# Moving one statistics step a stage earlier in an eight-image adaLN attention block

## The chip, the cores and the metric

One Trainium2 chip, one core. The metric is the device time of one execution in microseconds: 282.3 us is the median of three runs (281.98 to 282.66). The cases below call the engines TensorE (PE), VectorE (DVE), ScalarE (ACT), GpSimd (POOL), and the queue that issues the DMAs SyncE (SP).

## What is computed

Eight images x of 512 tokens by 256 channels go through an adaptive layer norm, an attention with a sparse mask, and a quantised linear layer, each with a gated residual:

```python
mod = (silu(c) @ wmod).reshape(8, 6, 1, 256);  sa, ca, ga, sb, cb, gb = ...   # ga, gb: sign kept, size at least 0.25
h = layernorm(x) * (1 + ca) + sa
q, k, v = h @ Wq.T + bq, h @ Wk.T + bk, h @ Wv.T + bv          # 16 heads of 16
scores = where(mask, q k^T, 0) / 4     # mask: j = i, i-1, i-2, i-4, ..., i-256
x = x + ga * (softmax(scores) @ v @ Wo.T + bo)
h = layernorm(x) * (1 + cb) + sb
x = x + gb * (dequant(quant_fp6_blocks_of_32(h)) @ dequant(quant(W)).T + bias)
```

Only ten offsets (0, 1, 2, 4, ..., 256) have a score of their own; all other positions share the score 0.

## The kernel before, in words

Channels lie on the partitions for q and k, tokens for v. VectorE makes the scores as ten products of q with a shifted k (`qk_product`, L1736). TensorE sums them per head (`head_sums`, L958, or L952 when the sum is split in pairs) and transposes them so that tokens lie on the partitions (`scores_by_token`, L984 and L989). ScalarE copies the sums to memory between these two steps (`copy_scores`, L1459 and L1461). The softmax is shared by VectorE (`softmax_max` L1815, differences L1819, `softmax_weights` L1832 to L1840) and ScalarE (`exps`, L1443 to L1453). VectorE then makes ten products of the weights with a shifted v (`pv_product`, L1869). GpSimd adds the products 1 to 7 into product 0 (`add`, L677). The products 1 to 7 lie in a ring of four buffers, so product n waits for the add of product n-4. The shifted copies of v are written and read by DMA (`spill_v`, `shift_v`). TensorE sums the rest while it transposes (`attention_transposes`, L901), and projects (`project`, L1010).

The image index b is a software pipeline, written out by hand: each engine has its own program, a list of steps in a fixed order, and semaphores hold the engines together. An engine does not go past a step that waits. The loop of iterations b = 0 to 5 does, in each iteration:

- the softmax and the value products of image b, and the q, k, v and score products of image b+1;
- the first layer norm of an image further ahead. `sums_before` (L1210) and `squares_before` (L1216 to L1223) on ScalarE give mean and variance of image b+3. `rstd_before` (L658, L660) on GpSimd turns the variance into 1/sqrt by a power of -1/2, and a product into the shift. `norm_before` (L1196) on ScalarE applies both. In the kernel before, norm_before(b+2) stands right after exps(b);
- the second half of the block for images behind: `take_x1` (L1239), `squares_after` (L1256 to L1264), `rstd_after` (L666, L668), `norm_after` (L1196), `modulate` (L385, L390), the block maxima and the quantisation on VectorE (L1745, L1765), the rounding to fp8 on ScalarE (`quantised`, L1439), the dequantisation on GpSimd (`dequantise_early`, L690), `xd_transposes` (L1031), `ffn` (L1089), `take_result` (L1425), `store`.

Both layer norms have 128x4 statistics, which already lie beside each other in shared 128x8 tiles (var, rstd, negmean, shift). Iterations 6 and 7 are written out after the loop, with their own orders. SyncE issues all DMAs in one list; a DMA whose condition is not met holds those behind it.

Of the kernel before, what the change touches and what calls it, by code (L numbers as in the profile page):

```python
# [5 lines left out]
ALU = mybir.AluOpType  # L6
# [20 lines left out]
def adaln_block(nc, x, wq, bq, wk, bk, wv, bv, wo, bo, wf, bf, cond, wmod, out):  # L27
# [41 lines left out]
    with ExitStack() as ctx:  # L69
# [236 lines left out]
        def rstd2_ready(b, half_=None):  # L306
            return s_rs2, NRS2 * upto_half(b, half_)
# [88 lines left out]
        def _(sp):  # L396
# [118 lines left out]
            for b in range(LAST - 1):  # L515
                if has(b + 3):
                    load_x(b + 3)
                if b > 0:
                    load_row_ga(b)
# [15 lines left out]
                if has(b - 2):  # L535
                    load_rows_mod(b - 1)
                if has(b - 3):
                    load_row_gb(b - 2)
# [9 lines left out]
            load_row_ga(LAST - 1)  # L548
# [31 lines left out]
        def _(pool):  # L580
# [80 lines left out]

            def rstd_after(b, half_=None):

                t, _, _ = halves(half_)
                pool.wait_ge(s_var2, upto_half(b, half_))
                nc.gpsimd.tensor_tensor(rstd2[:, t], var2[:, t], minus_half[:, t], ALU.pow).then_inc(s_rs2, 1)  # L666
                pool.wait_ge(s_rs2, NRS2 * upto_half(b, half_) - 1)
                nc.gpsimd.tensor_tensor(shift2[:, t], negmean2[:, t], rstd2[:, t], ALU.mult).then_inc(s_rs2, 1)  # L668
# [30 lines left out]
            for b in range(LAST - 1):  # L699
                if has(b - 2):  # L700
                    rstd_after(b - 2)
                if has(b - 3):
                    dequantise_early(b - 3)
                if b == 0:
                    rstd_before(2)
                add(b, 1)
                if has(b - 2):
                    modulate(pool, nc.gpsimd, b - 2)
                if has(b - 3):
                    gate_ffn(b - 3)  # L710
                add(b, 2)
                add(b, 3)
                add(b, 4)
                add(b, 5)
                if has(b + 3):
                    rstd_before(b + 3)
                else:
                    rstd_after(b - 1)
                add(b, 6)
                add(b, 7)  # L720
                gate_projection(b)
# [23 lines left out]
        def _(pe):  # L745
# [189 lines left out]
            def head_sums(b, which):  # L935

                by_pairs = which == 1 and 0 < b < 4
                pe.wait_ge(s_prod, NO * b + (SETS[which][1] if by_pairs else max(SETS[which])) + 1)
# [7 lines left out]
                if by_pairs:  # L946
                    for first in (0, 2):
                        pe.wait_ge(s_prod, NO * b + SETS[1][first + 1] + 1)
                        for c in range(NC):
                            for g in (first, first + 1):  # L950
                                n = SETS[1][g]
                                mm = nc.tensor.matmul(ps23[32 * g:32 * g + 32, 1, :], sel_sum[:, 1, c, :],  # L952
                                                      prod[:, n, c, :], start=False, stop=(c == NC - 1),
                                                      skip_group_check=True)
                elif which < 2:
# [21 lines left out]
            def scores_by_token(b):  # L977
                pe.wait_ge(s_s, 2 * b + (1 if b < LAST else 2))
# [6 lines left out]
                if b < LAST:  # L985
                    pe.wait_ge(s_s, 2 * b + 2)
# [198 lines left out]
        def _(act):  # L1185
# [295 lines left out]
            for b in range(LAST - 1):  # L1481
# [9 lines left out]
                elif ahead:  # L1491
                    norm_before(b + 2)
                if has(b - 2):
                    squares_after(b - 2)
                if has(b - 3):
                    quantised(b - 3)
# [6 lines left out]
                if has(b - 2):  # L1503
                    norm_after(b - 2)
# [25 lines left out]
                if not norm1:  # L1530
# [6 lines left out]
                if ahead:  # L1537
                    seed_q(b + 2)
                if not norm1:
# [439 lines left out]
```

## Time and profile before

| | us |
|---|---|
| median of three runs | 282.3 |
| the execution that was profiled | 282.66 |
| its span, first to last instruction | 280.8 |
| mean granted TensorE clock | 0.994 |
| VectorE busy | 254.6 |
| TensorE busy | 255.1 |
| ScalarE busy | 209.8 |
| GpSimd busy | 200.2 |

The stages can be told apart by the row of L1815 on VectorE (the maximum of the softmax), which runs once for each image: it starts at 59.40, 85.70, 113.17, 143.69, 174.56, 204.78 and 236.65 us for images 1 to 7. In the timelines a number in brackets is the time for which the engine was idle before a row, with what released it.

### The profile page before, as it was taken

The numbers are of one execution on the slowest core, as the hardware profiler recorded it, in microseconds if no ns is written. First come the engines' busy times: TensorE is split into PE (matmuls) and PEld (weight loads), VectorE is DVE, ScalarE is ACT, GpSimd is POOL, SyncE is SP. The second block draws the span as 40 slices with busy tenths as digits, with TensorE's granted clock in tenths as the row PEclk, the third lists the DMA queues.
The fourth block names the chain that finished last, engine by engine and source line by source line (L and its number), as shares of the span: only waits on it lengthen the run. The fifth ranks groups of instructions, "written<-read, shape, count | busy, mean of one in ns | idle before, by whom it ended". The sixth has DMA issues, their size and how long they took to land.

```text
span 280.8 us, 4383 instructions
## 1 busy us (share of the span) xinstructions
PE 255.1 (91%) x1356; PEld 161.7 (58%) x1356; DVE 254.6 (91%) x323; ACT 209.8 (75%) x564; POOL 200.2 (71%) x152
## 2 busy tenths in 40 slices
PE   6999996899999998988999899989998988997885
PEld 1754553258636742664558554774557755895664
DVE  3699799999999999999979996999979999999980
ACT  2377887876787995698969987998776676676753
POOL 6201439794976599989997899889999899935100
PEclk9999999999999999999999999999999899999999
DMA  7752986695784599247943597039822875640006
GB/s 222 189 197 76 321 282 198 215 348 187 217 289 150 164 281 295 74 162 244 341 144 96 195 362 247 16 90 368 261 94 84 265 222 178 218 145 14 0 3 224
DMA packets 54387, 53.90 MB, mean 192 GB/s; under 512 B 4095, under 2 KB 52813, under 8 KB 54365
## 3 DMA queue, kind: packets, MB, share of 16 engines
q1 hardware_dynamic: 54364, 53.63, 59.8%
q8 instruction: 11, 0.18, 0.2%
q14 instruction: 12, 0.09, 0.1%
HBM read 44.89 MB, written 8.72 MB: 191 GB/s over the span
## 4 chain that ended last, share of the span: by engine, by line
DVE 33%; PE 27%; ACT 16%; POOL 12%; issue 8%; DMA 2%; SPq 0%; DVEq 0%; POOLq 0%; ACTq 0%
POOL pv_buf L677 8%; DVE prod L1736 8%; DVE pv_buf L1869 6%; PE ps L1089 6%; PE ps L958 5%; ACT x_norm L1196 4%; DVE prod L1869 4%; DVE prod L1725 3%; PE ps L838 3%; PE ps L901 3%; PE ps L856 2%; DMA pv_buf<-in_L_wmod 2%; POOL x_norm L385 2%; ACT x L1239 2%; ACT ps L1342 1%
## 5 line engine op out<-in xcount | busy, mean ns | idle before, releaser
L677 POOL TENSOR_TENSOR pv_buf<-pv_buf 128x1024 f32<-128x1024 f32 x48 | 113.7, 2369 | 10.4 <-DVE pv_buf L1869 6.4
L1736 DVE TENSOR_TENSOR prod<-ps,kT 128x1024 f32<-128x1024 f32 (+4 forms) x70 | 75.0, 1106 | 0.0
L1869 DVE TENSOR_TENSOR pv_buf<-v_shift,ps 128x1024 f32<-128x1024 f32 x49 | 59.0, 1209 | 0.0
L856 PE MATMUL ps<-wT,h_cen 128*128 128x256 f32 x128 | 29.9, 379 | 0.0
L827 PE MATMUL ps<-hT,wT 128*128 128x512 f32 x64 | 29.6, 595 | 0.3 <-ACT hT L1285 0.2
L838 PE MATMUL ps<-hT,wT 128*128 128x512 f32 x64 | 29.4, 599 | 0.0
L1010 PE MATMUL ps<-wo_g,w_raw 128*128 128x256 f32 x112 | 28.1, 397 | 0.0
L856 PEld LDWEIGHTS ps<-wT,h_cen 128*128 128x128 f32 x128 | 23.9, 190 | 6.4 <-issue 3.8
L958 PE MATMUL ps<-prod,sel_sum 128*32 128x512 f32 x208 | 25.0, 598 | 0.6 <-DVE prod L1725 0.3
L1010 PEld LDWEIGHTS ps<-wo_g,w_raw 128*128 128x128 f32 x112 | 22.3, 199 | 4.0 <-issue 0.3
L658 POOL TENSOR_TENSOR rstd<-var,minus_half 128x4 f32<-128x4 f32 x8 | 8.1, 1015 | 22.2 <-ACT var L1223 21.0
L666 POOL TENSOR_TENSOR rstd<-var,minus_half 128x4 f32<-128x4 f32 (+1 forms) x9 | 9.0, 996 | 16.3 <-ACT var L1264 13.6
L838 PEld LDWEIGHTS ps<-hT,wT 128*128 128x128 f32 x64 | 11.7, 190 | 13.0 <-issue 12.4
L1089 PE MATMUL ps<-wf_g,w_raw 128*128 128x256 f32 x80 | 18.7, 379 | 0.0
L827 PEld LDWEIGHTS ps<-hT,wT 128*128 128x128 f32 x64 | 11.6, 190 | 10.5 <-issue 8.5
L1311 ACT ACTIVATE kT<-ps,bias_cols 128x512 f32<-128x512 f32 x16 | 10.9, 689 | 8.6 <-PE ps L827 8.6
L385 POOL TENSOR_TENSOR x_norm<-x_norm,rows_mod 128x1024 f32<-128x1024 f32 x6 | 14.2, 2366 | 3.9 <-ACT x_norm L1196 3.8
L1089 PEld LDWEIGHTS ps<-wf_g,w_raw 128*128 128x128 f32 x80 | 15.2, 190 | 2.3
L1196 ACT ACTIVATE x_norm<-x,shift,rstd 128x256 f32<-128x256 f32 x28 | 14.5, 596 | 2.6 <-POOL shift L668 2.6
L1196 ACT ACTIVATE x_norm<-x_in,shift,rstd 128x256 f32<-128x256 f32 x28 | 14.5, 589 | 1.3 <-POOL shift L660 1.3
L390 POOL TENSOR_TENSOR h<-x_norm,rows_mod 128x1024 f32<-128x1024 f32 x6 | 14.2, 2362 | 0.5
L958 PEld LDWEIGHTS ps<-prod,sel_sum 128*32 128x32 f32 x208 | 5.5, 109 | 15.4 <-issue 11.3
(218 smaller groups left out, 570.1 us busy)
## 6 DMA issues: line engine op xcount, KB each, us to landing
v_shift<-v_rows SPq DMA_DIRECT2D x56, 512.0 KB, 5.6
x_in<-in_L_attn_x SPq DMA_DIRECT2D x8, 512.0 KB, 3.8
v_rows<-v_base SPq DMA_DIRECT2D x8, 512.0 KB, 2.9
x_res<-in_L_attn_x SPq DMA_DIRECT2D x8, 512.0 KB, 6.1
out_x<-outb SPq DMA_DIRECT2D x5, 512.0 KB, 3.8
rows_mod<-mod_rows SPq DMA_DIRECT2D x7, 256.0 KB, 5.3
x<-in_L_wmod SPq DMA_DIRECT2D x1, 1024.0 KB, 8.3
row_ga<-mod_rows SPq DMA_DIRECT2D x8, 128.0 KB, 3.5
```

The source lines that it names most:

```text
L385: ops.tensor_tensor(normed[:, t, :], normed[:, t, :], rows[:, 0:1, :].broadcast_to([P, n, D]), ALU.mult).then_inc(scaled, 1)
L390: ops.tensor_tensor(dst[:, t, :], normed[:, t, :], rows[:, 1:2, :].broadcast_to([P, n, D]), ALU.add).then_inc(done, 1)
L677: nc.gpsimd.tensor_tensor(dst, dst, ring(b, n)[:, t:NT, :], ALU.add).then_inc(s_add, 1)
L827: mm = nc.tensor.matmul(ps23[:, j, :], wT[:, 1, k, P * j:P * j + P], hT[:, k, :], start=(k == 1), stop=(k == 0))
L838: mm = nc.tensor.matmul(ps01[:, j, :], wT[:, 0, k, P * j:P * j + P], hT[:, k, :], start=False, stop=(k == NC - 1), skip_group_check=True)
L856: mm = nc.tensor.matmul(ps23[:, k2, col:col + D], h_cen[:, k, P * t:P * t + P], wT[:, 2, k, :], start=(t % 2 == 0 and k == 0), stop=(t % 2 ...
L958: mm = nc.tensor.matmul(ps23[32 * g:32 * g + 32, 1, :], sel_sum[:, which, c, :], prod[:, n, c, :], start=(c == 0 and which == 0), stop=(c ...
L1010: mm = nc.tensor.matmul(ps[:, k2, col:col + D], attnT[:, k, P * t:P * t + P], wo_by[b][:, k, :], start=False, stop=(t % 2 == 1 and k == NC ...
L1089: mm = nc.tensor.matmul(ps[:, half_, col:col + D], xdT_by[b][:, k, P * t:P * t + P], wf_by[b][:, k, :], start=False, stop=(t % 2 == 1 and ...
L1196: ins = nc.scalar.activation(dst[:, t, :], src[:, t, :], ACT.Identity, scale=rstd[:, t:t + 1], bias=shift[:, t:t + 1])
L1736: nc.vector.tensor_tensor(prod[:, n, :, o:L], ps01[:, :, o:L], kT[:, b % 2, :, 0:L - o], ALU.mult).then_inc(s_prod, 1)
L1869: nc.vector.tensor_tensor(dst[:, at, :].rearrange("p t (h e) -> p t h e", e=DH), v_n.rearrange("p t (h e) -> p t h e", e=DH), weights, ALU ...
```

## The change

Five edits:

- The two power steps of iteration b become one for iterations 1 to 4 (`rstd_both`): it works on all eight columns, for the first norm of image b+3 and the second norm of image b-1. The second norm's statistics (`squares_after`) are therefore taken in the iteration in which x1 is taken, not in the next one, behind squares_before(b+3) and ahead of take_result and copy_scores.
- On ScalarE norm_before(b+3) stands at the end of iteration b, after seed_q, where norm_before(b+2) stood at the start of the iteration. norm_after(b-2) moves ahead of evacuate_v, and quantised(b-3) behind evacuate_attention.
- On GpSimd modulate(b-2), gate_ffn(b-3) and dequantise_early(b-3) stand ahead of all adds, gate_projection(b) between the adds 4 and 5, and the power step behind add 6 rather than add 5.
- On SyncE the loads of the modulation row and of the second gate stand ahead of spill_v, and the load of the first gate for image b+1 stands behind shift 4 of iteration b.
- On TensorE head_sums no longer has the form in pairs for images 1 to 3, and scores_by_token waits for both score copies before its first transpose.

```diff
         def rstd2_ready(b, half_=None):
-            return s_rs2, NRS2 * upto_half(b, half_)
+            return (s_rs1, NRS1 * (b + 5)) if has(b + 4) else (s_rs2, NRS2 * (upto_half(b, half_) - TAIL))
...
 # SyncE
             for b in range(LAST - 1):
                 if has(b + 3):
                     load_x(b + 3)
-                if b > 0:
-                    load_row_ga(b)
+                if has(b - 2):
+                    load_rows_mod(b - 1)
+                if has(b - 3):
+                    load_row_gb(b - 2)
                 spill_v(b + 1)
...
                 shift_v(b + 1, 4)
-                if has(b - 2):
-                    load_rows_mod(b - 1)
-                if has(b - 3):
-                    load_row_gb(b - 2)
+                load_row_ga(b + 1)
                 shift_v(b + 1, 5)
...
-            load_row_ga(LAST - 1)
...
 # GpSimd
+            def rstd_both(b):
+
+                pool.wait_ge(s_var1, b + 4)
+                pool.wait_ge(s_xnorm, b + 3)
+                pool.wait_ge(s_var2, b)
+                nc.gpsimd.tensor_tensor(rstd[:, :], var[:, :], minus_half[:, :], ALU.pow).then_inc(s_rs1, 1)
+                pool.wait_ge(s_rs1, NRS1 * (b + 3) + 1)
+                nc.gpsimd.tensor_tensor(shift[:, :], negmean[:, :], rstd[:, :], ALU.mult).then_inc(s_rs1, 1)
...
             for b in range(LAST - 1):
                 if has(b - 2):
-                    rstd_after(b - 2)
+                    modulate(pool, nc.gpsimd, b - 2)
                 if has(b - 3):
+                    gate_ffn(b - 3)
                     dequantise_early(b - 3)
                 if b == 0:
                     rstd_before(2)
                 add(b, 1)
-                if has(b - 2):
-                    modulate(pool, nc.gpsimd, b - 2)
-                if has(b - 3):
-                    gate_ffn(b - 3)
                 add(b, 2)
                 add(b, 3)
                 add(b, 4)
+                gate_projection(b)
                 add(b, 5)
-                if has(b + 3):
+                add(b, 6)
+                if has(b + 3) and has(b - 1):
+                    rstd_both(b)
+                elif has(b + 3):
                     rstd_before(b + 3)
-                else:
+                elif has(b - 1):
                     rstd_after(b - 1)
-                add(b, 6)
                 add(b, 7)
-                gate_projection(b)
...
 # TensorE
-                by_pairs = which == 1 and 0 < b < 4
-                pe.wait_ge(s_prod, NO * b + (SETS[which][1] if by_pairs else max(SETS[which])) + 1)
+                pe.wait_ge(s_prod, NO * b + max(SETS[which]) + 1)
...
             def scores_by_token(b):
-                pe.wait_ge(s_s, 2 * b + (1 if b < LAST else 2))
+                pe.wait_ge(s_s, 2 * b + 2)
...
-                if b < LAST:
-                    pe.wait_ge(s_s, 2 * b + 2)
...
 # ScalarE
-                elif ahead:
-                    norm_before(b + 2)
-                if has(b - 2):
-                    squares_after(b - 2)
-                if has(b - 3):
-                    quantised(b - 3)
+                if has(b - 2) and has(b + 2):
+                    norm_after(b - 2)
                 evacuate_v(b + 1, 1)
...
                     evacuate_attention(b - 1)
-                if has(b - 2):
-                    norm_after(b - 2)
+                if has(b - 3):
+                    quantised(b - 3)
...
-                if not norm1:
+                if has(b - 1):
                     squares_after(b - 1)
...
                 copy_scores(b + 1)
-                if ahead:
+                if has(b + 2):
                     seed_q(b + 2)
-                if not norm1:
+                if has(b + 3):
+                    norm_before(b + 3)
+                elif has(b - 1):
                     norm_after(b - 1)
```

## Rows read from the trace of the kernel before

**Rows 1.** The page: busy time and share of the span of each engine

```profile
PE 255.1 (91%) x1356; PEld 161.7 (58%) x1356; DVE 254.6 (91%) x323; ACT 209.8 (75%) x564; POOL 200.2 (71%) x152
```

**Rows 2.** Stretches; us, busy of each engine (x instructions), PEclk, DMA share, GB/s

```profile
143.69:174.56 30.87, 29.13 (x158) 18.56 (x158) 28.42 (x31) 26.97 (x76) 27.93 (x17) 1.00 0.62 205
```

**Rows 3.** Timeline of VectorE (start, us, instructions [idle before, releaser])

```profile
116.35 0.82 DVE L1837 TENSOR_TENSOR ps<-ps,em 128x640 f32<-128x640 f32 x1
...
143.69 0.89 DVE L1815 TENSOR_REDUCE mx<-ps 128x64 f32<-128x704 f32 x1 [1.88 <-PE ps L989]
...
146.88 0.83 DVE L1837 TENSOR_TENSOR ps<-ps,em 128x640 f32<-128x640 f32 x1
...
172.16 0.19 DVE L1750 TENSOR_SCALAR kept_scale<-ps 128x32 f32<-128x32 f32 x1
...
174.56 0.89 DVE L1815 TENSOR_REDUCE mx<-ps 128x64 f32<-128x704 f32 x1 [2.21 <-PE ps L989]
...
208.22 1.22 DVE L1791 TENSOR_TENSOR zq<-q,ps 128x1024 f32<-128x1024 fp8e4 x1 [1.61 <-ACT q L1439]
```

**Rows 4.** Timeline of TensorE in iteration 4

```profile
151.51 1.89 PE L856 MATMUL ps<-wT,h_cen 128*128 128x256 f32 x8
...
161.80 1.06 PE L1031 MATMUL ps<-ident,zq 128*128 128x128 f32 x8 [1.30 <-ACT x L1239]
```

**Rows 5.** Timeline of VectorE, iteration 0 into 1

```profile
55.50 2.34 DVE L1869 TENSOR_TENSOR pv_buf<-v_shift,ps 128x1024 f32<-128x1024 f32 x2
...
61.42 0.50 DVE L1832 TENSOR_TENSOR ps<-ps,em 128x320 f32<-128x320 f32 x1 [0.21 <-ACT ps L1448]
```

**Rows 6.** Timeline of GpSimd, iteration 0

```profile
55.98 1.02 POOL L658 TENSOR_TENSOR rstd<-var,minus_half 128x4 f32<-128x4 f32 x1 [1.49 <-ACT var L1223]
...
57.23 2.36 POOL L677 TENSOR_TENSOR pv_buf<-pv_buf 128x1024 f32<-128x1024 f32 x1
```

**Rows 7.** Timeline of ScalarE, start of iteration 1

```profile
60.33 0.26 ACT L1443 ACTIVATE em<-mx 128x64 f32<-128x64 f32 x1 [1.72 <-DVE mx L1815]
...
61.91 2.07 ACT L1196 ACTIVATE x_norm<-x_in,shift,rstd 128x256 f32<-128x256 f32 x4
```

**Rows 8.** GpSimd groups by form; busy us, mean ns | idle before

```profile
L658 POOL TENSOR_TENSOR rstd<-var,minus_half 128x4 f32<-128x4 f32 x8 | 8.1, 1015 | 22.2 <-ACT var L1223 21.0 <-DVE var L1645 1.2
...
L666 POOL TENSOR_TENSOR rstd<-var,minus_half 128x2 f32<-128x2 f32 x2 | 1.8, 924 | 6.5 <-ACT var L1264 3.8 <-DVE var L1620 2.7
...
L660 POOL TENSOR_TENSOR shift<-negmean,rstd 128x4 f32<-128x4 f32 x8 | 1.6, 200 | 0.6
```

**Rows 9.** Timeline of GpSimd, iteration 4

```profile
152.25 1.91 POOL L690 TENSOR_TENSOR zq<-q,kept_scale 128x1024 f32<-128x1024 fp8e4 x1
...
157.24 2.37 POOL L385 TENSOR_TENSOR x_norm<-x_norm,rows_mod 128x1024 f32<-128x1024 f32 x1 [0.75 <-ACT x_norm L1196]
...
162.02 1.26 POOL L648 TENSOR_TENSOR wf_g<-wT,row_gb 128x512 f32<-128x512 f32 x1
...
163.25 9.91 POOL L677 TENSOR_TENSOR pv_buf<-pv_buf 128x1024 f32<-128x1024 f32 x4
```

**Rows 10.** Timeline of ScalarE, iteration 4

```profile
145.48 0.71 ACT L1453 ACTIVATE ps<-score_buf 128x640 f32<-128x640 f32 x1 [0.34 <-DVE score_buf L1819]
...
148.38 0.20 ACT L1256 ACTIVATE negmean<-sum 128x4 f32<-128x4 f32 x1
...
150.83 1.13 ACT L1439 ACTIVATE q<-zq,tie 128x1024 fp8e4<-128x1024 f32 x1
...
172.35 0.60 ACT L1459 ACTIVATE score_buf<-ps 128x512 f32<-128x512 f32 x1 [1.13 <-PE ps L958]
```

**Rows 11.** Stretches of TensorE: us, busy (x instructions), PEclk, DMA share, GB/s

```profile
42.00:44.00 2.00, 0.00 (x0) 1.00 0.20 64
...
214.00:216.00 2.00, 1.08 (x11) 1.00 0.73 257
...
216.00:220.00 4.00, 3.72 (x10) 0.57 0.47 120
```

More of the change, by code:

```diff
@@ L666, in rstd_after @@
                 nc.gpsimd.tensor_tensor(rstd2[:, t], var2[:, t], minus_half[:, t], ALU.pow).then_inc(s_rs2, 1)
-                pool.wait_ge(s_rs2, NRS2 * upto_half(b, half_) - 1)
+                pool.wait_ge(s_rs2, NRS2 * (upto_half(b, half_) - TAIL) - 1)
                 nc.gpsimd.tensor_tensor(shift2[:, t], negmean2[:, t], rstd2[:, t], ALU.mult).then_inc(s_rs2, 1)
@@ L945, in head_sums @@
                         pe.wait_ge(s_v, NC * b + 1)
[L946 to L955, printed above, removed]
+                if which < 2:
                     for c in range(NC):
```

## The prediction

> **What bounds the kernel now.** I read the page's busy times first: VectorE and TensorE are both busy for 91% of the span, ScalarE for 75%, GpSimd for 71% [rows 1]. Then the stretches, one for each image. Between images 4 and 5 (30.87 us) four engines are close together: TensorE 29.1, VectorE 28.4, GpSimd 27.9, ScalarE 27.0 [rows 2]. So no engine has more than 4 us to spare, and what decides is where each of them waits. Third, the timeline of VectorE, which is the spine: it runs without a gap from one softmax to the next but for three waits, 1.88 and 2.21 us for the transposed scores and 1.61 us for a rounded tile [rows 3]. Fourth, what makes the scores late: TensorE idles 1.30 us ahead of the transposes of the dequantised tile, until ScalarE has taken x1 [rows 4]. The change can win no more than these waits, 1.9 + 2.2 + 1.6 = 5.7 us. I call T(b) the start of the softmax maximum of image b and W(b) the start of its first weight instruction on VectorE (L1832 or L1837). W is the point at which VectorE needs ScalarE's exponentials; before, it lies 3.19 us behind T in iterations 3 to 5 (143.69 to 146.88 [rows 3]). VectorE's program itself is not touched.
>
> **Iteration 0 into 1: norm_before(3) now stands ahead of exps(1) on ScalarE.** ScalarE doesn't pass a step that waits, so exps(1) waits behind norm_before(3), and this behind GpSimd's power step, which now comes after add 6. Value product 6 is ready at 55.50 + 2.34/2 = 56.7 [rows 5]. Add 6 takes 2.4, the power step 1.02 + 0.09 + 0.20 = 1.3 [rows 6, 8], norm_before 2.07 [rows 7], and from the start of exps to W there are 61.42 - 60.33 = 1.1 us [rows 5, 7]. Sum: 56.7 + 2.4 + 1.3 + 2.1 + 1.1 = 63.5, against 61.42 before. Term one: +2.1 us. GpSimd is free in time: gate_projection(0), moved ahead of add 5, puts add 5 some 1.0 later, to about 55.6, still ahead of 56.7. In the kernel before, the power step ran at 55.98, ahead of add 6, and norm_before at 61.91, behind exps: nothing waited.
>
> **Iteration 1 into 2: the same chain, now with the double power step.** The rows of VectorE repeat with the same distance (value product 6 ready 4.7 us ahead of W). The chain after it is 2.4 + P + 0.3 + 2.1 + 1.1, where P is the power on 128x8. No row has it. The bounds are 1.02 (as on 128x4) and 2.04 (two of them); the 128x2 form took 0.92 in the mean [rows 8], which would make it nearly flat, but the product of the same 128x4 size took only 0.20, so that 0.8 of the 1.02 is the power's own work on four columns. I take 1.66, two thirds of the way, nearer to that second reading. Chain 7.5, minus 4.7: term two, +2.7 us (2.1 to 3.1).
> The Trainium skill, "GPSIMD Engine Reference", section "Elementwise - side-by-side cycle accounting", puts a two-input instruction at a fixed dispatch and some 2.6 cycles for each element; by it four more columns would be nearly free, and the whole sum below 1.9 us smaller. The page speaks of adds; the 0.20 against 1.02 of the rows speaks against carrying it to the power.
>
> **Iterations 2 and 3.** In iteration 2 the chain ends in time: from here VectorE quantises between the maximum and W, and the lag from product 6 to W is some 8.5 us instead of 4.7. So W(3) = 116.35 [rows 3] + 4.8 = 121.15. VectorE can't give the 4.8 back, as it has no wait before T(4), and TensorE's score sums are held by VectorE's products. In iteration 3 the change does what it says: without squares_after and the rounding ahead of them, the v tiles are taken as soon as TensorE has them, and x1 comes 1.4 us earlier (after the second v product, ending at 153.24 [rows 4], ScalarE has 7.1 us of steps to the end of take_x1: 160.4 instead of 161.8). But squares_after (150.83 - 148.38 = 2.45 [rows 10]) now stands ahead of copy_scores, where ScalarE had 1.13 us to spare [rows 10], so the copies are 1.3 later: these two nearly cancel. Net I get T(4) some 3.3 us later than before instead of 4.8. That would be a gain of 1.5, if nothing else held W(4).
>
> **What holds W(4) and W(5): a loop over ScalarE and GpSimd.** exps, norm_after, modulate, gate_ffn, dequantise, adds 1 to 4, gate_projection, adds 5 and 6, rstd_both, norm_before, exps. Every step waits for the one ahead, by data or by the order on its engine. Its length: norm_after 2.0 (as norm_before [rows 7]); modulate and gate_ffn 163.25 - 157.24 = 6.0; dequantise 1.9; six adds of 9.91/4 = 2.48, 14.9; gate_projection 1.25 [rows 9]; rstd_both 1.95; norm_before 2.0; exps 0.5 + 0.71 + 0.1 = 1.3 [rows 7, 10]. Sum 31.3 us. VectorE's own work in a stage is 28.6 (143.69 to 172.35 [rows 3]). The loop starts at the end of exps(3), 121.05. So W(4) = 152.35 (before 146.88), and W(5), with the 0.3 us of means_of_v that iteration 4 has on ScalarE, = 183.9 (before 174.56 + 3.19 = 177.75). That is +6.1; I write +6.0, as the steps overlap by some hundredths. Of the saved power step (two of 1.3 become one of 1.95, 0.6 us) GpSimd gets the benefit as idle time only.
>
> **Iterations 5 and 6.** The power step of iteration 5 is the short one (-0.7), but quantised(3), 1.05, stands ahead of exps(6): 31.6 us, and VectorE's own way from W(5) to W(6) took (208.22 + 1.14) - (174.56 + 3.19) = 31.6 with its wait of 1.61 [rows 3]. Nothing changes: the wait for the rounded tile stays at about 1.5. From there on the programs are the same, and all are late by the same amount.
>
> **The other edits,** costed at nothing: the lost pairs form (both forms end behind value products and score products of VectorE, which come last; if that cover went, TensorE would gain, as 16 matmuls in pairs take twice as long). The later first transpose costs 0.5 us on TensorE, hidden behind VectorE where the scores have 1 us to spare, and counted in T(4). SyncE: spill_v now waits behind the loads for modulate and gate_ffn, up to 3.5 us later, and the shifts 5 to 7 and store behind gate_projection, some 6 us later. The shifted tiles are needed no sooner than 7 us into the next stage, and the landing of one takes 5.6; the least margin I find is over 8 us. If it were gone, product 5 would be late.
>
> **Sum.** Against the profiled execution: 282.66 + 6.0 = 288.7 us (span 280.8 to 286.8, 1.86 around it). That execution lies 0.36 above the median of 282.3, so I give 288.3.
>
> **Rivals.**
> A, the gain without the price (faster). If the statistics are ready whenever ScalarE reaches norm_before, the terms of 2.1 and 2.7 and the loop vanish. T(4) then follows the earlier x1: -1.7; iterations 4 to 6 hold that at most, with some 0.3 more: 280.3 us. It decides when the power step ends before seed_q does. For it: the change takes 4.5 us of ScalarE's work from ahead of the critical copies. Against it: product 6 is ready at 56.7 and ScalarE reaches norm_before 1.8 us ahead of exps(1)'s old start of 60.33 [rows 7], at 58.5, while an add alone takes 2.4.
> B, only iterations 0 and 1 pay. If the loop of 31.3 us has a step fewer (P at its lower end, and gate_ffn or the adds running beside what I put in line), W(4) and W(5) follow T: +3.4, 285.7 us. For it: the quantisation on VectorE covers 1.2 us of late exponentials. Against: GpSimd's rows show adds end to end.
> C, the clock. By the same walk TensorE now has some 3.4 us with nothing to do at the end of iteration 1 and 4.8 us in iteration 2, as VectorE's late score products hold it. The rows show a stretch of 4 us with a granted clock of 0.57, between the levels of 2.4 and 1.2 GHz, behind two microseconds that were half idle, and no fall behind an idle gap of 2 us [rows 11]. Such a stretch costs 1.7 us of TensorE's time, of which 1.0 and 1.2 are covered; or all of it, where the scores are late already: 289.5 to 291.5 us.
> The Trainium skill, "TensorE: Matmul & The Clock Gate", section "HAM oscillation - how this bites in real kernels", says that waits between bursts of matmuls take the array back to 1.2 GHz. By it both gaps, longer than any before, would cost: 290.5.
>
> **Chances.** The forecast 0.72, B 0.11, C 0.09, A 0.06, the rest 0.02. The forecast's own range is 286.4 to 289.4: P enters three times (iterations 1, 3, 4), -0.64 or +0.38 each. To B and C: 285.2 to 290.8. What a measurement here can tell from no change is 0.2%, 0.6 us. Faster by more than that: 0.07; within: 0.02; slower: 0.91.
>
> **What would show it.** VectorE: a wait of 2.3 us at L1832 of image 1 and 2.7 us more at that of image 2, put down to ScalarE's exps, where before there was 0.2. ScalarE: norm_before idle until GpSimd's shift, in iterations 0 to 4. T(3) at 118.0, T(4) 147.0, T(5) 178.2, T(6) 210.8. GpSimd: one power row of 128x8, of 1.0 to 2.0 us. TensorE: the wait for x1 at L1031 shrinks from 1.3 to some 0.4. Wrong I am if exps(1) starts before 61, if the time from W(3) to W(4) is under 30.5 us, or if TensorE's clock falls in iterations 1 or 2.

## The result and the profile after

The kernel after the change takes 289.59 us in the median of four executions (287.82 to 290.18), beside 282.14 us for the kernel before on the same chip (281.54 to 282.66): a ratio of 1.025, with a 95% interval of 1.020 to 1.031. That is 7.5 us slower. The execution that was profiled took 288.78 us, its span is 286.9 us (before 280.8), its mean granted clock 0.988. The forecast was 288.3 us, with a span of 286.8. The median lies inside the whole range of 285.2 to 290.8, and 0.2 us above the 286.4 to 289.4 that the forecast had for itself.

The page of the kernel after, which answers to [rows 1]; behind the busy times the granted clock in 40 slices of 7.2 us, and the chain that ended last by engine:

```profile
PE 250.5 (87%) x1356; PEld 161.0 (56%) x1356; DVE 254.7 (89%) x323; ACT 209.9 (73%) x564; POOL 198.0 (69%) x144
...
PEclk9999997999999998999999999999999999999999
...
DVE 42%; POOL 21%; PE 11%; ACT 11%; issue 11%; DMA 2%; SPq 0%; DVEq 0%; POOLq 0%; ACTq 0%
```

The same line on the page of the kernel before:

```profile
DVE 33%; PE 27%; ACT 16%; POOL 12%; issue 8%; DMA 2%; SPq 0%; DVEq 0%; POOLq 0%; ACTq 0%
```

The engines are busy for nearly the same times; only the span is longer. In the chain GpSimd has 21% of the span and TensorE 11%, where the kernel before had 12% and 27%. The path has moved from TensorE and its scores to GpSimd and the steps behind it.

The timeline of VectorE after (start, us, instruction, and in brackets the idle time before it with its releaser). L1807 is the maximum, whose start is T, L1824 and L1829 are the first weights, whose start is W. They answer to [rows 3, 5]:

```profile
63.82 0.50 DVE L1824 TENSOR_TENSOR ps<-ps,em 128x320 f32<-128x320 f32 x1 [2.19 <-ACT ps L1442]
...
92.73 0.50 DVE L1824 TENSOR_TENSOR ps<-ps,em 128x320 f32<-128x320 f32 x1 [2.83 <-ACT ps L1442]
...
118.18 0.88 DVE L1807 TENSOR_REDUCE mx<-ps 128x64 f32<-128x704 f32 x1
...
148.43 0.89 DVE L1807 TENSOR_REDUCE mx<-ps 128x64 f32<-128x704 f32 x1 [1.61 <-PE ps L983]
...
152.82 0.83 DVE L1829 TENSOR_TENSOR ps<-ps,em 128x640 f32<-128x640 f32 x1 [1.11 <-ACT ps L1447]
...
184.18 0.83 DVE L1829 TENSOR_TENSOR ps<-ps,em 128x640 f32<-128x640 f32 x1 [1.26 <-ACT ps L1447]
...
214.59 1.22 DVE L1783 TENSOR_TENSOR zq<-q,ps 128x1024 f32<-128x1024 fp8e4 x1 [1.53 <-ACT q L1433]
```

Two new waits for ScalarE's exponentials stand here, 2.19 and 2.83 us, where there was 0.21. In the stages behind them VectorE waits 1.61 us for scores and then 1.11 us more for exponentials. From T(7) on both programs run alike: T(7) is 6.3 us later, the span 6.1 us longer.

Where the exponentials are late, the timelines of ScalarE and GpSimd after, around iterations 0 and 1 (they answer to [rows 6, 7, 8]):

```profile
57.19 2.37 POOL L684 TENSOR_TENSOR pv_buf<-pv_buf 128x1024 f32<-128x1024 f32 x1 [1.26 <-DVE pv_buf L1861]
...
60.85 2.07 ACT L1190 ACTIVATE x_norm<-x_in,shift,rstd 128x256 f32<-128x256 f32 x4 [1.37 <-POOL shift L658]
...
85.47 2.37 POOL L684 TENSOR_TENSOR pv_buf<-pv_buf 128x1024 f32<-128x1024 f32 x1 [2.06 <-DVE pv_buf L1861]
...
87.79 1.65 POOL L665 TENSOR_TENSOR rstd<-var,minus_half 128x8 f32<-128x8 f32 x1
...
89.76 2.07 ACT L1190 ACTIVATE x_norm<-x_in,shift,rstd 128x256 f32<-128x256 f32 x4 [2.06 <-POOL shift L667]
```

Each row releases the next: add 6 (L684), the power (L656, L665), the shift, norm_before (L1190), and only then exps. The power on 128x8 takes 1.65 us, where 128x4 took 1.02 [rows 6, 8].

The loop over ScalarE and GpSimd stands in the chain of waits of the kernel after. These are pieces of it between 128 and 156 us (start, us, engine and line):

```profile
128.63 1.07 ACT q L1433
129.77 1.91 POOL zq L697
...
142.75 2.41 POOL pv_buf L684
...
147.61 1.65 POOL rstd L665
...
149.34 0.21 POOL shift L667
...
149.58 2.08 ACT x_norm L1190 x4
...
152.00 0.69 ACT ps L1447
...
153.02 1.97 ACT x_norm L1190 x4
...
155.13 2.36 POOL x_norm L385
```

No piece of VectorE or TensorE is in it from the rounding (L1433) at 128.63 to the exponentials that release W(5) at 184.18. From W(3) at 121.36 to W(4) is 31.46 us, from W(4) to W(5) 31.36 us. In the kernel before the two distances were 30.5 and 30.9 us [rows 3].

### The profile page after: what moved, and what is told of

It is laid out like the page before. It is cut to its first block, busy times and chain, and to the rows that moved or that the text cites. A ratio compares the mean times of both kernels' runs of the same rounds, so it can differ in the third digit from the quotient of the medians.

```text
span 286.9 us, 4372 instructions
## 1 busy us (share of the span) xinstructions
PE 250.5 (87%) x1356; PEld 161.0 (56%) x1356; DVE 254.7 (89%) x323; ACT 209.9 (73%) x564; POOL 198.0 (69%) x144
## 4 chain that ended last, share of the span: by engine, by line
DVE 42%; POOL 21%; PE 11%; ACT 11%; issue 11%; DMA 2%; SPq 0%; DVEq 0%; POOLq 0%; ACTq 0%
POOL pv_buf L684 15%; DVE prod L1728 12%; DVE pv_buf L1861 10%; ACT x_norm L1190 4%; DVE prod L1861 4%; DVE prod L1717 3%; PE ps L1083 2%; DMA pv_buf<-in_L_wmod 2%; POOL rstd L665 2%; PE ps L954 2%; DVE ps L1830 2%; DVE ps L1832 1%; POOL zq L697 1%; PE ps L862 1%; PE ps L844 1%
## 5 line engine op out<-in xcount | busy, mean ns | idle before, releaser
L684 POOL TENSOR_TENSOR pv_buf<-pv_buf 128x1024 f32<-128x1024 f32 x48 | 113.9, 2374 | 18.3 <-DVE pv_buf L1861 15.0
L954 PE MATMUL ps<-prod,sel_sum 128*32 128x512 f32 x256 | 31.6, 613 | 9.6 <-DVE prod L1728 9.2
L844 PE MATMUL ps<-hT,wT 128*128 128x512 f32 x64 | 29.1, 595 | 0.0
L1004 PE MATMUL ps<-wo_g,w_raw 128*128 128x256 f32 x112 | 26.4, 379 | 0.0
L1004 PEld LDWEIGHTS ps<-wo_g,w_raw 128*128 128x128 f32 x112 | 21.2, 190 | 3.5
L954 PEld LDWEIGHTS ps<-prod,sel_sum 128*32 128x32 f32 x256 | 6.8, 110 | 28.8 <-DVE prod L1728 14.8
L1190 ACT ACTIVATE x_norm<-x_in,shift,rstd 128x256 f32<-128x256 f32 x28 | 14.5, 589 | 7.6 <-POOL shift L667 4.9
L844 PEld LDWEIGHTS ps<-hT,wT 128*128 128x128 f32 x64 | 11.7, 190 | 12.4 <-issue 12.4
L656 POOL TENSOR_TENSOR rstd<-var,minus_half 128x4 f32<-128x4 f32 x4 | 4.1, 1014 | 20.7 <-ACT var L1217 19.5
L833 PEld LDWEIGHTS ps<-hT,wT 128*128 128x128 f32 x64 | 12.2, 200 | 10.6 <-issue 9.3
L1190 ACT ACTIVATE x_norm<-x,shift,rstd 128x256 f32<-128x256 f32 x28 | 14.5, 589 | 4.3 <-POOL shift L675 4.3
L1279 ACT ACTIVATE hT<-ps,cols 128x512 f32<-128x512 f32 x16 | 12.3, 772 | 3.0 <-PE ps L807 2.3
```

Source lines behind the costliest of these rows:

```text
L684: nc.gpsimd.tensor_tensor(dst, dst, ring(b, n)[:, t:NT, :], ALU.add).then_inc(s_add, 1)
L833: mm = nc.tensor.matmul(ps23[:, j, :], wT[:, 1, k, P * j:P * j + P], hT[:, k, :], start=(k == 1), stop=(k == 0))
L844: mm = nc.tensor.matmul(ps01[:, j, :], wT[:, 0, k, P * j:P * j + P], hT[:, k, :], start=False, stop=(k == NC - 1), skip_group_check=True)
L1004: mm = nc.tensor.matmul(ps[:, k2, col:col + D], attnT[:, k, P * t:P * t + P], wo_by[b][:, k, :], start=False, stop=(t % 2 == 1 and k == NC ...
L1190: ins = nc.scalar.activation(dst[:, t, :], src[:, t, :], ACT.Identity, scale=rstd[:, t:t + 1], bias=shift[:, t:t + 1])
```

## Experiments

Each is an edit of the kernel before or of the change, and was timed beside the kernel before on the same chip. There were three series, in which the kernel before took 282.50, 282.58 and 283.41 us (the third holds the squares alone, power step and pairs together, SyncE's order and the three orders). Across series ratios are compared.

### The two steps that make the chain, undone one at a time

**norm_before(b+3) back behind exps, as norm_before(b+2)** (in the change):

```diff
+                elif ahead:
+                    norm_before(b + 2)
                 if has(b - 2) and has(b + 2):
                     norm_after(b - 2)
...
-                if has(b + 3):
-                    norm_before(b + 3)
-                elif has(b - 1):
+                if not has(b + 3):
                     norm_after(b - 1)
```

> The changed kernel with one step put back: norm_before(b+2) stands right behind exps(b) again; squares_after, rstd_both behind add 6, and all of the other engines' orders stay as changed. My theory (the exponentials are held behind norm_before, which waits for a power step behind add 6): VectorE's waits at the first weight row of images 1 and 2 go back from 2.2 and 2.8 us to 0.2, the waits of 1.1 and 1.3 us at images 4 and 5 go, and the time falls to 280 to 282 us, rival A of the prediction. Rival (the longer way over squares_after and the adds costs the time, wherever the norm stands): stays above 286 us.

290.06 us (289.69 to 290.94), ratio 1.027 [1.024, 1.030]. My theory fell and its rival held: undoing the step that I blamed gave back nothing. TensorE and VectorE of this kernel:

```profile
85.60 0.66 PE L980 MATMUL ps<-ident,score_buf 128*128 128x128 f32 x4 [2.66 <-ACT score_buf L1455]
...
86.81 0.89 DVE L1807 TENSOR_REDUCE mx<-ps 128x64 f32<-128x704 f32 x1 [1.52 <-PE ps L983]
...
88.84 0.50 DVE L1824 TENSOR_TENSOR ps<-ps,em 128x320 f32<-128x320 f32 x1 [0.21 <-ACT ps L1442]
...
114.16 1.11 PE L980 MATMUL ps<-ident,score_buf 128*128 128x128 f32 x4 [2.62 <-ACT score_buf L1455]
...
115.92 4.24 PE L844 MATMUL ps<-hT,wT 128*128 128x512 f32 x8
...
179.98 0.89 DVE L1807 TENSOR_REDUCE mx<-ps 128x64 f32<-128x704 f32 x1 [4.25 <-PE ps L983]
```

The waits for exponentials are gone (0.21 at 88.84), but VectorE now waits for the scores, from 1.52 us in iteration 1 to 4.25 in iteration 4. The scores wait for the copies (L1455), and these stand behind squares_after. Behind the gap the transpose and the projection run slow: the x4 row takes 1.11 us at 114.16 instead of 0.66, the eight L844 matmuls 4.24 us, where they take 3.60 at full clock. The granted clock was at its lower level again between 148 and 150 us (0.50), ahead of the 4.25 us, so that wait is the squares and the clock together. T(5) is 5.4 us later than before, and the wait for the rounded tile of iteration 6 is 2.93 us instead of 1.61. So the change has a second price of about the size of the first. In the change itself the first hides most of it, as VectorE is late already.

**The power step ahead of add 6 again** (in the change): the block of rstd_both, rstd_before and rstd_after stands above `add(b, 6)` instead of below it.

> The changed kernel with the power step ahead of add 6 instead of behind it (one exchange on GpSimd in each iteration); norm_before stays ahead of exps. My theory: the chain to the exponentials loses an add of 2.4 us, but in iteration 0 the variance (57.5 us) then sets it: wait at image 1 about 0.9 instead of 2.2, at image 2 about 0.8 instead of 2.8, the loop of 31.3 becomes 28.8 and binds no more. Time 283 to 285 us. Rival (the order of ScalarE alone costs, whatever GpSimd does): stays at 289; rival (clock gaps carry a good part): 286 to 287.

284.85 us (284.54 to 285.34), ratio 1.008 [1.006, 1.011]. The theory held. Of 7.5 us this one move gives 4.7 back. What is left has another sign in VectorE's rows: 0.90 and 0.56 us for exponentials in iterations 1 and 2, but 0.82, 1.93, 1.64 and 2.56 us for scores ahead of T(1), T(2), T(4) and T(5). The granted clock was 0.50 between 54 and 56 us and between 88 and 90 us here, so the clock has a part in it too.

### Each step alone, in the kernel before

**norm_before(b+3) at the end of iteration b, power ahead of add 6:**

```diff
-                elif ahead:
-                    norm_before(b + 2)
...
                 if ahead:
                     seed_q(b + 2)
+                if norm1:
+                    norm_before(b + 3)
```

> The kernel before with one edit: norm_before(b+3) at the end of iteration b on ScalarE instead of norm_before(b+2) behind exps(b). The power step stays ahead of add 6, squares_after stays where it was. My theory (the place of the norm alone is harmless, since here the power step ends before ScalarE gets to it): exps of images 1 and 2 start some 0.3 us later, x1 comes 2 us earlier, 280 to 282.5 us. Rival (the norm ahead of exps costs by itself): 285 or more, with waits of 1.5 us or more at the first weight rows.

281.31 us (280.95 to 281.83), ratio 0.995 [0.994, 0.997]. So the early norm is harmless by itself, and a little faster.

**The same, with the power step behind add 6:**

> The same with a second edit: the power step behind add 6. Nothing else of the change is there: no joint power, no moved squares, no pairs lost. My theory (chain value product 6, add 6, power, norm, exps): waits at the first weight row of images 1 and 2 of 2.1 us each, and of 1 to 2.4 us for images 4 and 5: 286 to 289 us. Rival (the chain only hurts together with squares_after ahead of the copies): 283 or less.

291.23 us (290.48 to 293.28), ratio 1.032 [1.028, 1.035]. Against the kernel above only one GpSimd step has been moved, past one add, and that costs 9.9 us. The mechanism held; its size was outside what I expected. ScalarE and VectorE of this kernel:

```profile
60.71 2.07 ACT L1196 ACTIVATE x_norm<-x_in,shift,rstd 128x256 f32<-128x256 f32 x4 [1.83 <-POOL shift L660]
...
63.68 0.50 DVE L1832 TENSOR_TENSOR ps<-ps,em 128x320 f32<-128x320 f32 x1 [2.19 <-ACT ps L1448]
...
91.95 0.50 DVE L1832 TENSOR_TENSOR ps<-ps,em 128x320 f32<-128x320 f32 x1 [2.19 <-ACT ps L1448]
...
121.78 0.83 DVE L1837 TENSOR_TENSOR ps<-ps,em 128x640 f32<-128x640 f32 x1 [1.12 <-ACT ps L1453]
...
153.38 0.83 DVE L1837 TENSOR_TENSOR ps<-ps,em 128x640 f32<-128x640 f32 x1 [2.39 <-ACT ps L1453]
...
185.29 0.83 DVE L1837 TENSOR_TENSOR ps<-ps,em 128x640 f32<-128x640 f32 x1 [2.37 <-ACT ps L1453]
```

All five waits are for exponentials. The loop is longer than in the change (31.60 us from W(3) to W(4) and 31.91 from W(4) to W(5)); GpSimd has two power steps and its other work in the old order here. It pays in iteration 3 too (1.12 us) and at the rounded tile of iteration 6 (2.72 us). Neither had I foreseen.

### The second price: squares_after ahead of copy_scores

**The norm behind exps and squares_after behind the copies** (in the change): as the first experiment, and `squares_after(b - 1)` moved behind `seed_q(b + 2)`.

> The changed kernel with the norm behind exps again (as in the first experiment, which stayed at 290.1 us) and squares_after(b-1) behind copy_scores and seed_q instead of ahead of them. New theory after the first experiment (squares_after ahead of the score copies is a second price of its own, of 2.5 us on ScalarE in each of iterations 1 to 4, hidden behind the first in the changed kernel): VectorE's waits for the transposed scores at images 2 and 3 vanish, those at images 4 and 5 fall below 2 us, exps come up to 1 us late: 281 to 283.5 us. Rival (the rest of the price is TensorE's clock or GpSimd's order): stays at 287 or more.

285.78 us (284.91 to 287.52), ratio 1.012 [1.009, 1.016]. Up to W(5) the theory held: W(5) at 177.16 us, before 177.74. The time is outside the 281 to 283.5 us that I expected, because VectorE then waits 4.65 us for the rounded tile of image 3, where before it was 1.61:

```profile
210.69 1.22 DVE L1783 TENSOR_TENSOR zq<-q,ps 128x1024 f32<-128x1024 fp8e4 x1 [4.65 <-ACT q L1433]
```

On ScalarE the rounding of image 3 (209.45 to 210.49) stands behind the squares of image 4 (203.4 to 206.0), its power step on GpSimd (from 206.14) and its norm (207.47 to 209.45). So the orders of the last iterations are a place of their own, and I had not walked them. No run undoes GpSimd's new order alone, so whether it has a part in the 3.3 us that are left is open.

**Only the squares moved, in the kernel before:**

```diff
-                if has(b - 2):
-                    squares_after(b - 2)
                 if has(b - 3):
                     quantised(b - 3)
...
-                if not norm1:
+                if has(b - 1):
                     squares_after(b - 1)
```

> The kernel before with one step moved: squares_after(b-1) at the end of iteration b ahead of copy_scores, as in the change, instead of at the head of the next. norm_before, the power step, the quantisation and the head sums stay. Theory, formed after the norm's place was undone in the change and nothing was won: the 2.4 us of squares ahead of the copied scores cost by themselves: the transposed scores come 1 to 2 us late in iterations 1 to 4, and the time is 283.5 to 286.5 us. Rival, the prediction's reading: what stands ahead of the copies is made good by the squares gone from the head of the iteration (x1 is taken 1.4 us earlier), so the time stays within 0.6 us of 282.3.

284.79 us (283.33 to 287.22), ratio 1.006 [1.003, 1.010]: 1.8 us slower by the ratio, 1.4 by the medians. The theory held and the prediction's reading fell, by a small amount. ScalarE, TensorE and VectorE of this kernel, end of iteration 1, and VectorE in iterations 3 and 4:

```profile
84.88 0.58 ACT L1459 ACTIVATE score_buf<-ps 128x512 f32<-128x512 f32 x1
...
85.52 0.66 PE L984 MATMUL ps<-ident,score_buf 128*128 128x128 f32 x4 [1.72 <-ACT score_buf L1459]
...
86.70 0.89 DVE L1813 TENSOR_REDUCE mx<-ps 128x64 f32<-128x704 f32 x1 [0.54 <-PE ps L989]
...
145.17 0.89 DVE L1813 TENSOR_REDUCE mx<-ps 128x64 f32<-128x704 f32 x1 [2.35 <-PE ps L989]
...
178.56 0.89 DVE L1813 TENSOR_REDUCE mx<-ps 128x64 f32<-128x704 f32 x1 [3.09 <-PE ps L989]
```

The copy at 84.88 came at 82.42 in the kernel before. T(2), T(4) and T(5) are 1.0, 1.5 and 4.0 us later than there, but T(1) is already 0.56 us later, before the moved step acts; so the moved squares make 0.4, 0.9 and 3.4. Behind T(4) the clock fell here (0.50 between 146 and 148 us, and eight L838 matmuls in 5.38 us), so the 3.4 is squares and clock together. The profiled execution took 287.08 us at a clock of 0.982, the four at 0.999 took 283.3 to 284.6, beside 282.2 to 284.4 for all of the kernel before. The median of these four is 0.65 us above that of the kernel before. So the squares seem to cost little where the clock holds, and a part of the 1.8 us goes with the clock. One more thing makes this less than a full test of the prediction's reading: TensorE still waits 1.30 us for x1 here, as in [rows 4], so the earlier x1 that was to pay for the squares did not come. It comes in the two kernels above that have norm_before behind exps (a wait of 0.38). With the squares behind the copies, T(4) and T(5) are 0.5 and 0.9 us earlier than before (143.18 and 173.71), which is less than the 1.7 I had counted. With the squares ahead they are 3.4 and 5.4 us later, the slow stretches of the clock included.

### The clock and the pairs

**The head sums in pairs again** (in the change): the branch by_pairs of head_sums put back.

> The changed kernel with TensorE's head sums of images 1 to 3 in the pairs form again; all else as changed. My theory: the time stays within 0.5 us of the changed kernel, 289.6, as VectorE's products end last; if the gaps act by the clock, the pairs fill part of them and it gains some 0.5 us. Rival (losing the pairs form is what made it slower): back to 284 or less.

287.92 us (287.60 to 289.39), ratio 1.020 [1.017, 1.022]. By the ratios the gain is 1.6 us, for an edit that the prediction costed at nothing. The two intervals overlap between 1.020 and 1.022, so the size is less sure than the clock. Stretches of TensorE (us, busy (x instructions), granted clock, DMA share, GB/s) in iteration 2, first the change, then with the pairs:

```profile
108.00:111.00 3.00, 0.00 (x0) 1.00 1.09 346
111.00:114.00 3.00, 2.23 (x16) 0.78 1.06 364
114.00:118.00 4.00, 3.27 (x21) 0.74 1.05 325
```

```profile
108.00:111.00 3.00, 1.91 (x8) 1.00 1.10 348
111.00:114.00 3.00, 1.91 (x8) 1.00 1.11 370
114.00:118.00 4.00, 3.27 (x19) 1.00 0.98 316
```

In the change all 16 matmuls of the middle sum wait for the last of four products: TensorE does nothing for 3 us and the clock falls to 0.78 and 0.74. With the pairs the first half runs inside the gap, and the clock stays at 1.00. The eight matmuls of one pair take as long as sixteen in fours (1.91 us), so the same sum keeps TensorE busy twice as long. The slow stretch does not reach VectorE at once: from W(2) to T(3) both kernels take 25.45 us. But the L844 matmuls start at 117.91, with the pairs at 116.72: 1.2 us later, of which 0.35 are there already at W(2). The rounding behind them on ScalarE is as late, and GpSimd waits for it, first in the change, then with the pairs:

```profile
129.77 1.91 POOL L697 TENSOR_TENSOR zq<-q,kept_scale 128x1024 f32<-128x1024 fp8e4 x1 [0.64 <-ACT q L1433]
```

```profile
128.67 1.91 POOL L697 TENSOR_TENSOR zq<-q,kept_scale 128x1024 f32<-128x1024 fp8e4 x1
```

The way from W(3) to W(4) takes 31.46 us in the change and 30.70 with the pairs. That is 0.8 of the 1.6 us. Where the rest lies is open, since it is in executions that were not profiled. The profiled execution with the pairs was the slowest of its six, 289.39 us at 0.982: its clock fell between 148 and 150 us (0.50), and VectorE waits 2.98 us for the scores of T(5), where the change waits 1.36.

The change never had a mean clock above 0.988 (5 executions); this kernel had 0.999 or 1.000 in four of six, and those four took 287.6 to 288.0 us. The quickest execution of the change, 287.82 us at 0.988, is no slower than they are.

**The gaps filled with idle matmuls** (in the change): 10 in iteration 1 and 16 in iteration 2, of three rows in bf16 (not the 128 rows that the expectation names), into a bank that is free then, ahead of the middle sum. They compute nothing of the result.

> The changed kernel with idle matmuls (bf16, 128x512, results not used) in TensorE's two gaps: 10 ahead of the second head sums in iteration 1, 16 in iteration 2. If the granted clock (0.976 to 0.988 in the runs of the changed kernel, 0.994 before) carries the spread of its times (287.8 to 290.2), the mean clock rises to 0.99 or more and the median falls by about 1 us, to 288.3 to 288.7. If the falls are covered by VectorE, the clock rises but the time stays within 0.5 us of 289.6. The waits at images 1 and 2 stay as they are in both.

290.46 us (288.52 to 291.32), ratio 1.027 [1.024, 1.031], clock 0.971 to 0.982. A miss: neither the clock nor the time got better. TensorE of this kernel, iteration 2:

```profile
106.79 3.62 PE L759 MATMUL ps<-ones 3*128 3x512 bf16 x16
...
111.47 3.62 PE L954 MATMUL ps<-prod,sel_sum 128*32 128x512 f32 x16 [1.06 <-DVE prod L1731]
```

After 3.62 us of filler and 1.06 us idle the 16 sums take 3.62 us, against 1.92 at full rate. In this kernel the filler did not bring what the pairs bring. Whether one with 128 rows would was not tried, so why it failed stays open.

**Power step and pairs put back together** (in the change):

> Two parts of the change undone together: the power step ahead of add 6 again (alone it gave 284.85 us) and the head sums in pairs again (alone 287.92 us). Theory: the two prices are separate, the first is the chain from add 6 over the power to the exponentials, the second the half clock behind the first long gap of TensorE. Then the gains add: 289.6 - 4.7 - 1.7 = 283.2 us (282.6 to 284.0) at a granted clock of 1.0. Rival: with the shorter chain the gaps of TensorE are already short enough, so the pairs bring nothing more: 284.6 to 285.2.

285.93 us (283.99 to 287.09), ratio 1.009 [1.006, 1.012], against 1.008 with the power step alone. The gains do not add, so the theory fell and the rival's bound held in the ratio. The time goes with the mean clock: four executions at 0.988 to 0.994 took 284.0 to 284.6 us, six at 0.976 to 0.982 took 285.3 to 287.1. In the profiled one the gap is ahead of the transposes, which wait for the copied scores:

```profile
85.83 0.66 PE L990 MATMUL ps<-ident,score_buf 128*128 128x128 f32 x4 [2.58 <-ACT score_buf L1465]
...
86.75 5.29 PE L844 MATMUL ps<-hT,wT 128*128 128x512 f32 x8
```

2.58 us idle for the copied scores, and then eight matmuls in 5.29 us instead of 3.60. Without the first price the second one makes the gap.

### SyncE's order, and two faster kernels

**SyncE's order undone** (in the change): load_row_ga(b) at the head of iteration b, the rows for modulate and gate_ffn behind `shift_v(b + 1, 4)`.

> The change with only SyncE's order undone: load_row_ga(b) at the head of iteration b, the rows for modulate and gate_ffn behind shift_v 4. Theory (as predicted): the shifted tiles, spills and stores have more than 8 us to spare in either order, so nothing moves: 289.0 to 290.2 us, within 0.2% of the change. Rival: the later spill_v and shifts cost something, so the time falls by 0.6 us or more.

289.81 us (289.12 to 289.99), ratio 1.023 [1.020, 1.027], the change's own 1.025. VectorE's waits are the same to 0.02 us: nothing in SyncE's order costs or gives anything that these four executions can tell.

**Two orders of ScalarE, in the kernel before.** The sums of the layer norm ahead are split around evacuate_xd in iterations 3 and 4, so that the tile is copied out earlier. And the last rounding stands ahead of norm_after(4):

```diff
-                if norm1 and b > 0:
+                if norm1 and 0 < b < 3:
                     sums_before(b + 3)
...
+                if norm1 and b > 2:
+                    sums_before(b + 3, (0, 1))
                 if has(b - 3):
                     evacuate_xd(b - 3)
+                if norm1 and b > 2:
+                    sums_before(b + 3, (2, 3))
...
-                if not norm1:
+                if not norm1 and b < LAST - 2:
                     norm_after(b - 1)
 
             quantised(LAST - 4)
             exps(LAST - 1)
+            norm_after(LAST - 3)
```

> A candidate, the kernel before with two other orders on ScalarE. In iterations 3 and 4 the four sums of sums_before go into ScalarE's waits ahead of and behind evacuate_xd, so that take_x1 comes 1.6 us earlier; and norm_after(4) goes behind quantised(3) and exps(6). By the waits read on VectorE (1.9, 2.2 and 1.6 us) I expect 278 to 280 us, with waits for scores of about 0.5 and 0.8 us and none for the rounded tile; rival (the waits are then set by another engine, TensorE's own 28.4 us and GpSimd's): 281 to 282.5.

279.58 us (279.43 to 279.97), ratio 0.990 [0.988, 0.992]. The theory held: the waits of [rows 3] shrink from 1.88 and 2.21 us to 0.50 and 0.82, the third is gone, and a wait of 1.29 us for GpSimd's modulated tile is new. This kernel beats both.

**The same with the early norm_before:**

> The kernel before with three orders of ScalarE changed: norm_before(b+3) at the end of iteration b (alone 281.3 us), the sums of iterations 3 and 4 split around evacuate_xd, and quantised(3) ahead of norm_after(4) (these two together 279.6 us). Theory: the first takes 2.07 us from ahead of the first v tile at the head of each iteration, which VectorE needs later, the others remove other waits, so part of the gain adds: 278.4 to 279.2 us. Rival: after the two others the bound is GpSimd (a wait of 1.29 us for the modulated tile appeared) and the norm's place brings nothing: 279.3 to 280.2.

279.39 us (278.93 to 280.43), ratio 0.988 [0.984, 0.991]. Against 0.990 for the two orders alone the intervals overlap, so whether the gains add is not told apart. Its span is 277.3 us, that of the kernel above 278.0, each in one execution.

## Why the prediction came out as it did, step by step

**Term one, +2.1.** It measured +2.0: W(1) is 2.4 us later, of which 0.4 are already there at T(1) (59.81 against 59.40), before the change acts. The wait is 2.19, forecast 2.3.

**Term two, +2.7.** W(2) is 5.0 later in all, so +2.6; the wait is 2.83. The power on 128x8, for which I chose 1.66 between 1.02 and 2.04, took 1.65 us.
The Trainium skill, "GPSIMD Engine Reference", section "Elementwise - side-by-side cycle accounting", gives some 2.6 cycles for each element of a two-input instruction, by which four more columns would be nearly free. The trace disagrees for the power: 0.63 us for four columns.

**Iteration 2 and the loop.** T(3) was forecast at 118.0 and came at 118.18. W(3) to W(4) was forecast at 31.2 us and is 31.46, W(4) to W(5) 31.55 and is 31.36. The loop holds W where I put it: forecast 152.35 and 183.9, measured 152.82 and 184.18. One member differs: in iteration 3 the rounding ended last ahead of GpSimd's dequantisation, 0.64 us after gate_ffn, and it was late by the half clock of iteration 2. Here the forecast had luck. The steps of the loop overlap by more than I allowed, and where the clock holds the same way takes 30.70 us (the kernel with the pairs back), not 31.2; the slow clock filled that up.

**The step that failed: "these two nearly cancel".** I set squares_after ahead of the copies against x1 taken 1.4 us earlier and wrote T(4) at 147.0 and T(5) at 178.2. They came at 148.43 and 179.65, with waits of 1.61 and 1.36 us for scores. x1 did come as forecast (the wait for it is 0.39, forecast 0.4), but the earlier x1 is worth 0.5 to 0.9 us, not 1.7, and the squares alone cost 1.8 us in the kernel before, a part of it by the clock. In the change's own time this miss is covered, since W(4) and W(5) hang on the loop. But it made **rival A**, "the gain without the price", wrong beyond its premise. I wrote that with the statistics always ready the kernel would take 280.3 us. With norm_before behind exps it never waits for them ahead of the exponentials, and takes 290.06.

**The other step that failed: the lost pairs form, costed at nothing.** The time of the matmuls was covered, as said. What I left out is that the pairs keep TensorE at work inside the gap. Without them the clock falls in iteration 2, and putting them back gives 1.6 us by the ratios, of which the trace shows 0.8 on the way from W(3) to W(4). At a clock of 1.0 the change with pairs takes 287.6 to 288.0 us, so my sum of 288.3 is near the price of a kernel whose clock does not fall. The sum had no term for it, and the median of the change lies 1.3 us above it. So the forecast comes near the measured time partly because its premise of a full clock costs less than 2 us.

**Rival C, the clock.** It was right in part. The clock fell in iteration 2, behind 4.40 us idle, and not in iteration 1, behind 2.39 us (TensorE after, the two gaps):

```profile
82.86 1.92 PE L954 MATMUL ps<-prod,sel_sum 128*32 128x512 f32 x16 [2.39 <-DVE prod L1728]
...
111.77 2.81 PE L954 MATMUL ps<-prod,sel_sum 128*32 128x512 f32 x16 [4.40 <-DVE prod L1728]
```

The 16 sums take 1.92 us in the first and 2.81 in the second. It also fell in iteration 0, behind 2.53 us idle (0.60 between 44 and 46 us), which costs nothing that VectorE shows: from T(0) to T(1) both kernels take 27.38 us. By my own list a fall in iteration 2 is one of the signs that would make me wrong, and 289.59 lies at the lower end of C's 289.5 to 291.5. C is the forecast's own walk with the clock added, and its number fits the median better than 288.3 does; of its two stretches one came. With the pairs back the loss is 5.4 us (287.92 against 282.50 in its series), so 1.6 to 2.0 us go with the lost pairs. The 5.4 us are what the chain over GpSimd and the squares ahead of the copies make together; the one hides the other, so they do not come apart into two terms.
The Trainium skill, "TensorE: Matmul & The Clock Gate", section "HAM oscillation - how this bites in real kernels", lets waits between bursts of matmuls take the array back to 1.2 GHz. The trace agrees for the gap of 4.40 us, and for that of 2.53 us in iteration 0; behind that of 2.39 us the clock stayed at 1.00.

**Iterations 5 and 6.** "Nothing changes" held: the wait for the rounded tile is 1.53 us, forecast 1.5, and T(6) is 211.22, forecast 210.8. **Rival B** fell, as its premise (a loop with a step fewer) fell. **SyncE** at nothing held.

## What to carry to other kernels

When a step is moved ahead of a critical one, look for the slowest engine that feeds it: the early norm costs nothing while the power runs ahead of the add, and 9.9 us when it runs behind. Undo one price before you call a change understood, because a second one of the same size can lie beside it and show only then. Before you cost a split of TensorE's work at nothing, ask what stands in the gap if the split goes.

## What the runs showed of the hardware that I had not expected

- Idle matmuls of three rows in bf16, 3.62 us of them end to end, were followed by head sums at half rate (3.62 us for 16); with head sums in fp32 pairs inside the gap the clock stayed at 1.00, where it was 0.78 without them.
- The length of one gap did not tell whether the clock falls. In iteration 0 TensorE idled 2.52 us in the kernel before and 2.53 in the change, and the same eight transposes took 1.14 and 1.97 us:

```profile
44.23 1.14 PE L814 MATMUL ps<-ident,x_norm 128*128 128x128 f32 x8 [2.52 <-ACT x_norm L1196]
```

```profile
44.64 1.97 PE L820 MATMUL ps<-ident,x_norm 128*128 128x128 f32 x8 [2.53 <-ACT x_norm L1190]
```

- Ahead of T(4) TensorE idled 1.55 us in the change and in the first experiment alike, with the same rows behind it; then the eight L844 matmuls took 3.68 us in the one and 5.38 in the other. A gap of 2.58 us ahead of the transposes was followed by half clock in the kernel with power and pairs put back. What decides it is open. One kernel's mean clock also differs from execution to execution (0.976 to 0.994 there), and its time by up to 3 us.
- GpSimd's power grows with the columns, but not by an even step: 1.02 us for 128x4 and 1.65 for 128x8, while 128x2 took 0.70 or 1.15. The product behind it takes 0.20 us for 128x4 and for 128x8.
